# Selective scan and mixture of experts on eight cores: constants of log A and the bias split moved behind chunk 0's normalising, more zero products, six own inputs on TensorE

## The diff under test

Three small constants made from log A and the gate's bias leave the head of ScalarE's program and come behind chunk 0's normalising; VectorE's split of the biases moves likewise, behind chunk 1's first normalising. TensorE runs 18 zero products at the start in place of 12, and then 2 and 4 more between its first steps; it turns the bias ahead of chunk 1's head, and projects B and C of chunk 0 ahead of delta. TensorE makes the inputs of six own units in place of two, GpSimd of ten in place of fourteen; of the near units VectorE makes six in place of five and GpSimd three in place of four. Other states are weighed by GpSimd, and many steps stand before other units. `POOL_U` named all chunks, so that its removal changes nothing.

```diff
--- before.py
+++ after.py
@@ -36,16 +36,15 @@
 H_RING, P_RING = 3, 2
 
 
-PE_INPUT = {'near': (6, 8, 9, 11, 12, 13, 14), 'far': (0, 5, 7, 9, 10, 12, 13, 15), 'own': (9, 15)}
-DVE_INPUT = {'near': (0, 2, 3, 5, 15), 'far': (3, 4), 'own': ()}
-DIAG_ACT = {'near': (13, 14), 'far': (0,), 'own': (9,)}
+PE_INPUT = {'near': (4, 6, 9, 11, 12, 13, 14), 'far': (0, 5, 7, 9, 10, 12, 13, 15), 'own': (2, 3, 9, 12, 13, 14)}
+DVE_INPUT = {'near': (0, 1, 3, 5, 10, 15), 'far': (3, 4), 'own': ()}
+DIAG_ACT = {'near': (13, 14), 'far': (0,), 'own': (2, 3, 9)}
 ACT_AHEAD = 1
-POOL_C = (3, 8, 13, 14)
+POOL_C = (2, 3, 10, 12)
 DIAG_AHEAD = 2
 C_AHEAD, SUM_LAG, WEIGH_LAG, POOL_LAG = 0, 3, 1, 3
-POOL_U = (0, 1, 2, 3)
-
-START_FILL, OWN_FILL, UNIT_FILL = 12, 8, 3
+
+START_FILL, OWN_FILL, UNIT_FILL = 18, 8, 3
 LAST_FILL = (6, 4, 0)
 CHAIN_FILL = {"y": 2, "gated": 0, "xn2": 6, "second": 2, "route": 5}
 BATCHES = ((0, 0, 4), (1, 0, 1), (1, 1, 4), (2, 0, 4), (3, 0, 4))
@@ -55,77 +54,77 @@
 
 STEPS = {
     "pe": {
-        0: [("turn", 0, 0), ("head", 1, 0), ("bias", 0, 0), ("conv", 0, 1), ("turn", 1, 0), ("z", 0, 0), ("br", 0, 0),
-            ("z", 0, 1), ("turn", 2, 0), ("bt", 0, 0)],
+        0: [("fill", 0, 2), ("turn", 0, 0), ("bias", 0, 0), ("fill", 0, 4), ("head", 1, 0), ("conv", 0, 1), ("turn", 1, 0),
+            ("br", 0, 0), ("z", 0, 0), ("z", 0, 1), ("turn", 2, 0)],
         1: [("conv", 1, 1)],
-        3: [("ut", 0, 0), ("z", 1, 0)],
+        3: [("bt", 0, 0), ("ut", 0, 0), ("z", 1, 0)],
         4: [("conv", 2, 1)],
         6: [("z", 1, 1)],
-        8: [("br", 1, 0)],
+        7: [("br", 1, 0)],
         9: [("bt", 1, 0)],
-        10: [("ut", 1, 0)],
-        12: [("z", 2, 0)],
-        13: [("z", 2, 1)],
+        11: [("ut", 1, 0)],
+        12: [("z", 2, 0), ("z", 2, 1)],
         14: [("br", 2, 0), ("ut", 2, 0)],
         15: [("bt", 2, 0)],
-        19: [("turn", 3, 0)],
+        17: [("turn", 3, 0)],
         21: [("conv", 3, 0), ("conv", 3, 1), ("gate", 3, 0)],
         22: [("gate", 3, 1)],
-        23: [("z", 3, 0)],
+        24: [("z", 3, 0)],
         30: [("z", 3, 1)],
         32: [("br", 3, 0)],
         36: [("bt", 3, 0)],
         45: [("ut", 3, 0)],
     },
     "act": {
-        0: [("std", 0, 0), ("norm", 0, 0), ("std", 1, 0), ("bias", 0, 0), ("turn", 0, 0), ("std", 2, 0), ("silu", 0, 0),
-            ("silu", 0, 1), ("turn", 1, 0), ("soft", 0, 0), ("soft", 0, 1), ("std", 3, 0), ("norm", 2, 0)],
+        0: [("std", 0, 0), ("norm", 0, 0), ("std", 1, 0), ("decays", 0, 0), ("turn", 0, 0), ("std", 2, 0), ("bias", 0, 0),
+            ("silu", 0, 0), ("silu", 0, 1), ("turn", 1, 0), ("soft", 0, 0), ("soft", 0, 1), ("std", 3, 0), ("norm", 2, 0)],
         1: [("norm", 2, 1), ("turn", 2, 0), ("silu", 1, 0)],
         2: [("silu", 1, 1), ("silu", 2, 0), ("bt", 0, 0)],
-        6: [("silu", 2, 1), ("soft", 1, 0)],
+        4: [("soft", 1, 0)],
+        6: [("silu", 2, 1)],
         8: [("soft", 1, 1)],
         9: [("std", 4, 0), ("br", 1, 0)],
         13: [("soft", 2, 0)],
-        14: [("soft", 2, 1), ("ut", 2, 0)],
+        14: [("norm", 3, 1), ("soft", 2, 1)],
         15: [("bt", 2, 0)],
-        16: [("norm", 3, 1)],
-        23: [("silu", 3, 0), ("silu", 3, 1), ("gate", 3, 0)],
+        19: [("turn", 3, 0)],
+        23: [("silu", 3, 0), ("silu", 3, 1)],
+        24: [("gate", 3, 0)],
         26: [("gate", 3, 1)],
-        30: [("soft", 3, 0), ("soft", 3, 1)],
+        28: [("soft", 3, 0)],
+        30: [("soft", 3, 1)],
         34: [("part", 3, 0)],
-        38: [("part", 3, 1)],
-        43: [("part", 3, 2)],
-        45: [("sigm", 3, 0)],
-        47: [("ut", 3, 0)],
+        38: [("part", 3, 1), ("sigm", 3, 0)],
+        47: [("ut", 3, 0), ("part", 3, 2)],
     },
     "dve": {
-        0: [("stats", 0, 0), ("bias", 0, 0), ("shift", 0, 0), ("norm", 0, 1), ("stats", 1, 0), ("shift", 1, 0), ("norm", 1, 0),
-            ("head", 1, 0), ("stats", 2, 0), ("stats", 3, 0), ("conv", 0, 0), ("shift", 2, 0), ("norm", 1, 1), ("delta", 0, 0),
-            ("br", 0, 0), ("R", 0, 0), ("shift", 3, 0), ("delta", 0, 1), ("R", 0, 1), ("conv", 1, 0)],
+        0: [("stats", 0, 0), ("shift", 0, 0), ("norm", 0, 1), ("stats", 1, 0), ("shift", 1, 0), ("norm", 1, 0), ("bias", 0, 0),
+            ("stats", 2, 0), ("head", 1, 0), ("shift", 2, 0), ("conv", 0, 0), ("stats", 3, 0), ("norm", 1, 1), ("br", 0, 0),
+            ("delta", 0, 0), ("R", 0, 0), ("delta", 0, 1), ("shift", 3, 0), ("R", 0, 1), ("conv", 1, 0)],
         1: [("conv", 2, 0), ("ut", 0, 0)],
         5: [("delta", 1, 0)],
-        6: [("delta", 1, 1), ("stats", 4, 0)],
-        8: [("R", 1, 0), ("bt", 1, 0)],
-        10: [("shift", 4, 0), ("ut", 1, 0)],
-        11: [("R", 1, 1), ("const", 0, 0), ("halo", 3, 0)],
-        12: [("delta", 2, 0), ("R", 2, 0)],
-        13: [("delta", 2, 1), ("br", 2, 0)],
-        15: [("R", 2, 1), ("norm", 3, 0)],
-        17: [("turn", 3, 0)],
+        6: [("stats", 4, 0), ("delta", 1, 1)],
+        8: [("bt", 1, 0)],
+        9: [("R", 1, 0)],
+        10: [("ut", 1, 0)],
+        11: [("R", 1, 1), ("const", 0, 0), ("delta", 2, 0)],
+        12: [("halo", 3, 0), ("shift", 4, 0)],
+        13: [("R", 2, 0), ("delta", 2, 1), ("R", 2, 1), ("norm", 3, 0), ("br", 2, 0)],
+        14: [("ut", 2, 0)],
         29: [("delta", 3, 0), ("delta", 3, 1)],
         32: [("br", 3, 0)],
         35: [("bt", 3, 0)],
     },
     "pool": {
-        0: [("u", 0, 0), ("experts", 0, 1), ("u", 0, 1)],
-        2: [("experts", 0, 2), ("experts", 0, 3)],
-        5: [("u", 1, 0)],
-        9: [("u", 1, 1)],
-        16: [("u", 2, 0)],
-        17: [("u", 2, 1)],
+        0: [("experts", 0, 1), ("u", 0, 0)],
+        1: [("experts", 0, 2), ("u", 0, 1)],
+        8: [("experts", 0, 3), ("u", 1, 0)],
+        11: [("u", 1, 1)],
+        12: [("u", 2, 0)],
+        16: [("u", 2, 1)],
         35: [("u", 3, 0)],
-        36: [("rest", 3, 0)],
-        42: [("rest", 3, 1), ("u", 3, 1)],
+        37: [("u", 3, 1), ("rest", 3, 0)],
+        41: [("rest", 3, 1)],
     },
 }
 
@@ -472,7 +471,9 @@
                     "z": (delta_made.sem, delta_made.after(c, h + 1)), "br": (br_copied[c], 1),
                     "bt": (bt_copied[c], 1), "ut": (ut_copied[c], 1)}[step]
 
-        pe_jobs = [job for q in sorted(STEPS["pe"]) for job in STEPS["pe"][q]]
+        pe_jobs = [job for q in sorted(STEPS["pe"]) for job in STEPS["pe"][q] if job[0] != "fill"]
+        quiet = [job[0] for job in STEPS["pe"][0]]
+        assert "fill" not in quiet[quiet.index("conv"):] and all(job[0] != "fill" for q in STEPS["pe"] if q for job in STEPS["pe"][q])
 
         def place_free(pe, *job):
 
@@ -775,7 +776,19 @@
                 act.wait_ge(gate_log, 1)
                 s.activation(gate[:], gate[:], ACT.Exp, scale=-1.0).then_inc(gate_made, 1)
 
+            def make_decays():
+
+                load_exp_and_log()
+                act.wait_ge(small_loaded, 16)
+                s.activation(eA[:], log_a, ACT.Exp).then_inc(exp_a, 1)
+                act.wait_ge(exp_a, 1)
+                s.mul(negA[:].rearrange("p h n -> p (h n)"), eA[:], -1.0).then_inc(neg_a, 1)
+                s.mul(neg_bg[:], bg_c, -1.0).then_inc(neg_a, 1)
+                act.wait_ge(neg_a, 2)
+
             def front(step, c, h):
+                if step == "decays":
+                    make_decays()
                 if step == "bias":
                     copy_bias()
                 if step == "std":
@@ -838,12 +851,6 @@
                 last.then_inc(e_made, 1)
 
             load_exp_and_log()
-            act.wait_ge(small_loaded, 16)
-            s.activation(eA[:], log_a, ACT.Exp).then_inc(exp_a, 1)
-            act.wait_ge(exp_a, 1)
-            s.mul(negA[:].rearrange("p h n -> p (h n)"), eA[:], -1.0).then_inc(neg_a, 1)
-            s.mul(neg_bg[:], bg_c, -1.0).then_inc(neg_a, 1)
-            act.wait_ge(neg_a, 2)
             act.wait_ge(ident_made, 2)
             made = 0
             for q in range(len(units)):
@@ -1053,7 +1060,7 @@
                     split_bias()
                 if step == "delta":
                     make_delta(c, h)
-                if step == "u" and c not in POOL_U:
+                if step == "u":
                     make_u(c, h)
                 if step == "R":
                     make_sums(c, h)
@@ -1418,7 +1425,10 @@
             pe.wait_ge(ident_made, 2)
             for q, (part, n, h) in enumerate(units):
                 for step, c, i in STEPS["pe"].get(q, ()):
-                    front(step, c, i)
+                    if step == "fill":
+                        fill(banks[:, 7], i)
+                    else:
+                        front(step, c, i)
                 if by_pe[q]:
                     make_input(q)
                 if part == "own":
```

## What the kernel has to compute

```python
xc = silu(causal_conv4(x) + conv_b)                 # along the tokens, by channel
delta = softplus(xc @ Wd.T + bd); Bm = xc @ Wb.T; Cm = xc @ Wc.T
A = -exp(log_a)
h = exp(A * delta_t) * h + delta_t * xc_t * B_t     # token by token, for each state
y_t = sum over states of h * C_t
out = (y * sigmoid(x @ Wg.T + bg)) @ Wo.T + bo
# then: layernorm, sigmoid scores of 8 experts, the best two of each token,
# square(relu(.)) experts in bfloat16, and the shared expert
```

## Where the time went without the edit

| | us |
|---|---|
| time, median of 3 runs | 259.79 (258.18 to 259.81) |
| time of the profiled execution | 260.08 |
| its span, slowest core | 258.2 (cores: 255.0 to 258.2) |
| busy: TensorE products / VectorE / ScalarE / GpSimd | 207.2 / 194.9 / 147.9 / 111.3 |

### Its profile

How to read it: one execution, slowest core, us unless ns; L and a number is a source line. 1 busy time by engine, 2 the same in 40 slices (tenths; PEclk the granted TensorE clock), 3 DMA queues, 4 the chain that set the end, 5 groups by cost and what they waited for, 6 DMA issues and landing times. The chain is left out here.

```text
span 258.2 us, 3253 instructions; the slowest of 8 cores (255.0 to 258.2 us)
## 1 busy us (share of the span) xinstructions
PE 207.2 (80%) x1073; PEld 132.7 (51%) x1073; DVE 194.9 (76%) x347; ACT 147.9 (57%) x221; POOL 111.3 (43%) x73
## 2 busy tenths in 40 slices
PE   8479546686899557999998974949497999899994
PEld 2233222334487356447688833537265765356563
DVE  2690639893989675989978899999999765353763
ACT  1456477959677096899898944362433013254452
POOL 1110760214641129529999899475963300000000
PEclk9759858779799998999999996879979999999999
DMA  5863299911100086224252223031000000000002
GB/s 133 277 74 55 61 186 159 217 41 41 51 0 3 11 180 223 86 83 151 91 176 86 85 81 107 15 152 53 0 0 0 0 3 0 1 3 0 0 0 85
DMA packets 8497, 19.16 MB, mean 74 GB/s; under 512 B 1056, under 2 KB 3616, under 8 KB 8352
## 3 DMA queue, kind: packets, MB, share of 16 engines
q1 hardware_dynamic: 7328, 15.80, 19.7%
q0 software_dynamic: 1152, 3.15, 8.3%
HBM read 21.31 MB, written 0.79 MB: 86 GB/s over the span
## 5 line engine op out<-in xcount | busy, mean ns | idle before, releaser
L1381 PE MATMUL banks<-diag,uT 128*128 128x128 f32 x400 | 49.8, 283 | 6.7 <-ACT diag L813 2.9
L1381 PEld LDWEIGHTS banks<-diag,uT 128*128 128x128 f32 x400 | 48.0, 197 | 12.2 <-issue 6.0
L1093 DVE SCALAR_TENSOR_TENSOR ring<-banks,ring 128x1024 f32<-128x1024 f32 x32 | 38.0, 1219 | 4.9 <-PE banks L1381 3.4
L634 POOL TENSOR_TENSOR ring<-u,Bb 128x1024 f32<-128x1024 f32 x12 | 29.0, 2439 | 16.2 <-DMA Bb<-bc_far 8.4
L1104 DVE TENSOR_TENSOR_SCAN xin<-banks,h_first,ring 128x512 f32<-128x512 f32 x28 | 34.1, 1263 | 0.0
L637 POOL TENSOR_TENSOR ring<-u_own,Bb 128x1024 f32<-128x1024 f32 x14 | 32.6, 2358 | 2.4 <-DMA Bb<-bc_own 1.4
L837 ACT ACTIVATE banks<-delta_own,negA 128x512 f32<-128x512 f32 x28 | 18.1, 681 | 25.6 <-DVE xin L1104 25.6
L1414 PE MATMUL banks<-still 128*128 128x512 bf16 x93 | 28.9, 441 | 1.1 <-DVE still L901 1.1
L601 POOL TENSOR_TENSOR u<-delta,xc 128x512 f32<-128x512 f32 x6 | 9.2, 1528 | 31.8 <-DVE delta L961 31.8
L1090 DVE SCALAR_TENSOR_TENSOR ring<-banks,ring 128x512 f32<-128x512 f32 x32 | 20.5, 682 | 2.5 <-ACT ring L837 1.7
L833 ACT ACTIVATE banks<-R,negA 128x1024 f32<-128x1024 f32 x16 | 17.6, 1110 | 3.6 <-DVE ring L1093 3.4
(11 more groups left out here) (166 smaller groups left out, 356.8 us busy)
## 6 DMA issues: line engine op xcount, KB each, us to landing
Bb<-bc_far SPq DMA_DIRECT2D x8, 512.0 KB, 3.9
Bb<-bc_own SPq DMA_DIRECT2D x6, 512.0 KB, 3.8
xin<-x SPq DMA_DIRECT2D x3, 512.0 KB, 8.8
wuT<-w_up POOLq DMA_DIRECT2D x4, 384.0 KB, 9.3
wdT<-w_down POOLq DMA_DIRECT2D x4, 384.0 KB, 11.0
Bb<-bc_near SPq DMA_DIRECT2D x3, 512.0 KB, 7.4
xpT<-w_tail SPq DMA_DIRECT2D x1, 1032.0 KB, 8.3
Cb<-bc_own SPq DMA_DIRECT2D x4, 256.0 KB, 4.7
```

What stands on the lines that cost most here:

```text
L634: g.tensor_tensor(sum_in_sbuf(q), u[:, h, a:b], row, ALU.mult).then_inc(input_pool, 1)
L1093: last = v.scalar_tensor_tensor(out=drop, in0=keep, scalar=1.0, in1=drop, op0=ALU.mult, op1=ALU.mult, accum_out=acc[:, 1, h, n:n + 1])
L1381: last = t.matmul(sum_in_psum(q)[:, col:col + P], uT[:, a // P + k, i * P:(i + 1) * P], diag[:, d % DIAGS, k * P:(k + 1) * P], start=True, ...
```

## Timing with the edit

Faster: a run takes 1.4% less time than it did.

| | before | after |
|---|---|---|
| time, median (range) | 259.31 us (258.18 to 259.81, 4 runs) | 255.64 us (254.71 to 256.12, 4 runs) |
| ratio | | 0.986 (95%: 0.9812 to 0.9909) |
| span of the slowest core in the profile | 258.2 us | 254.2 us |

What follows compares the result with a forecast made beforehand. VectorE, full in the own part, was taken to set the end. About 3.5 us from the opening, less about 1 us for a near input and some far waits, was to leave some 3 us: 256.5 us, range 252.5 to 261.0.

Steps and rivals of the forecast that it cites:

- The opening was to give 3.5 us: Opening, a chain into everything behind: earlier normalising and a faster convolution bring about 3.5 us to the near part.
- The wait for the constants: Opening, ahead of chunk 0's logarithm: moving the small constants and three operations away gives up to 1.4 us to the normalising.
- The convolution was to start a little earlier: Opening, TensorE: bias split and four filling products give most back, so the convolution may start only some 0.3 us earlier.
- The zero products were to hold the clock: Opening, TensorE: fillings hold the clock, the convolution's eight products take 3.4 us, not 6.70; 3.3 saved, 2.5 counted.
- The own part was put at 0: Own units: VectorE, busy 14.93 of 15 us, keeps its 16 scans and 12 weighings, so moving inputs gains nothing by itself.
- One near input more on VectorE: Near units: one more input made by VectorE takes about 1 us back from the opening's gain.
- The feared way to slower: Own part: TensorE keeps its low clock, inputs take about 3.9 us, some four scans wait about 1 us each; 263 us.

## Looking back

### Why the prediction was right in its time and wrong in its reasons

The time forecast was 256.5 us (252.5 to 261.0), and 255.64 was measured, 0.986 of the kernel before. But the step that carried the forecast failed, and gains that it did not count hid this, so that the time came out is luck. Its sum did not add up either: 3.5 us won in the opening less 1 us and some more leaves at most 2.5, and 256.5 lies 3.3 under the 259.79 that it started from. The main cause of the gain is two things that the forecast valued at nothing or at a loss: VectorE's add of the state sums no longer runs into GpSimd's products, and VectorE loses waits in the near units. A wait for GpSimd alone, in the kernel before, gave 0.992 (258.22 us against 260.16); the new makers of the near inputs with the steps of units 1 to 9 alone gave 0.9939. Their product is 0.986, the ratio of the whole change, though each has an interval of 0.4% to either side, which leaves room for a smaller gain of the later steps (below).

**The opening was to give 3.5 us and gave nothing.** With the opening put back the changed kernel took 256.05 us, 0.9816 of the kernel before, no slower than with it. Three steps of that term failed.

- *The wait for the constants was to cost up to 1.4 us.* After the change the logarithm of chunk 0 starts 1.8 us behind the start of the first statistics on all eight cores, which is the statistics' own length (1.40 and 0.36 us). Before it did so on five of eight already: there the arrival of x bound it, not the constants. On the other three the constants cost 0.8 to 1.6 us, 1.3 on the core that was read.
- *The convolution was to start a little earlier.* On the slowest core it started at 16.11 us (14.39 on the slowest core of before). Over the eight cores it came 6.5 to 7.8 us behind the logarithm, before 5.9 to 6.5. The convolution needs the head of chunk 1. The bias's transposes, for which TensorE waited 1.5 us on every core, and four zero products, which took 1.89 us on the slowest core at the slow clock, now stand ahead of the head's.
- *The zero products were to hold the clock, so that the eight products take 3.4 us in place of 6.7.* On the slowest core they took 6.58 us. On core 0 the granted clock was 1.00 from 13 to 20 us and they took 3.67 us, and that gained nothing either. Its timeline after, and then before:

```profile
13.10 3.67 PE L1308 MATMUL banks<-xpT,gate 128*128 128x512 f32 x8 [0.72 <-DVE xpT L989]
...
15.88 1.40 DVE L915 BATCH_NORM_STATS2 bnst<-xin 128x6 f32<-128x256 f32 x4
...
17.47 1.03 DVE L932 TENSOR_SCALAR xn<-xin,rstd,shift 128x256 f32<-128x256 f32 x3
...
17.91 1.09 PE L1266 MATMUL banks<-ident,xn 128*128 128x128 f32 x6 [1.13 <-DVE xn L932]
...
19.88 3.01 PE L1327 MATMUL banks<-xc,wf 128*32 128x512 f32 x4 [0.89 <-ACT xpT L708]
...
26.95 0.69 DVE L968 SCALAR_TENSOR_TENSOR delta<-spl,banks 128x512 f32<-128x512 f32 x1 [3.29 <-ACT spl L729]
...
29.18 0.69 DVE L968 SCALAR_TENSOR_TENSOR delta<-spl,banks 128x512 f32<-128x512 f32 x1 [0.22 <-ACT spl L729]
...
29.96 1.27 DVE L980 TENSOR_TENSOR_SCAN R<-one,R,delta 128x512 f32<-128x512 f32 x1
...
31.27 1.30 ACT L850 ACTIVATE banks<-R,negA 128x512 f32<-128x512 f32 x2
```

```profile
13.88 5.29 PE L1301 MATMUL banks<-xpT,gate 128*128 128x512 f32 x8 [1.46 <-ACT xpT L710]
...
23.77 0.69 DVE L961 SCALAR_TENSOR_TENSOR delta<-spl,banks 128x512 f32<-128x512 f32 x1 [4.45 <-ACT spl L728]
...
28.34 0.68 DVE L961 SCALAR_TENSOR_TENSOR delta<-spl,banks 128x512 f32<-128x512 f32 x1
...
29.06 2.40 DVE L973 TENSOR_TENSOR_SCAN R<-one,R,delta 128x512 f32<-128x512 f32 x1
29.11 1.26 POOL L601 TENSOR_TENSOR u<-delta,xc 128x512 f32<-128x512 f32 x1 [0.67 <-DVE delta L961]
...
31.49 1.30 ACT L837 ACTIVATE banks<-R,negA 128x512 f32<-128x512 f32 x2 [1.94 <-DVE R L973]
```

The convolution ends at 16.77 us in place of 19.17. Then TensorE waits for chunk 1's normalising, which VectorE now does behind chunk 3's statistics (15.88; before the change these came ahead of the convolution), and projects B (19.88) ahead of delta. So the first half's delta comes at 26.95 in place of 23.77, and the second half's at 29.18 in place of 28.34: the 2.4 us won are lost and 0.8 more. The near exponential needs the running sum of that second delta. This took 2.40 us before, beside GpSimd's product of delta and x, and 1.27 after, when GpSimd's second product comes later, behind loads of experts (2.39 or 2.40 and 1.27 on all eight cores). So the first near exponential comes at 31.27 in place of 31.49. The new opening thus has a gain of 1.1 us that the forecast did not name, and on this core its other steps lose nearly as much.

**The own part was put at 0 because VectorE is full there, and is worth about 2 us.** With this part alone put back the changed kernel took 258.37 us, 0.9938 of the kernel before in place of 0.986, so it is worth 0.8%. The step overlooked the instruction ahead of the part. The add of the two state sums reads two operands in SBUF; beside GpSimd's unbroken row of products it took 1.90 us, and 0.19 where GpSimd stood still. With states 2 and 3 made by TensorE, GpSimd's next input is that of state 4, whose buffer, one of five, comes free with the last far sum, and the add slips in. The Trainium skill, "SBUF — State Buffer", section "Who interferes with whom", says that a VectorE instruction with two SBUF inputs contends with a GpSimd one that reads SBUF, that the ports they share are an exclusive lock, and that the order of issue decides who blocks. The traces agree: in the row of seven the add starts behind GpSimd's running product on all eight cores and ends 0.04 to 0.06 us behind its end, after 1.89 to 1.91 us on seven of them; with GpSimd made to wait it takes 0.19 us on all eight.

**One near input more on VectorE was to take 1 us back, and the moved steps had no term of their own; the near and far units gave 1.6 to 2.5 us.** With near inputs and all steps from unit 1 on put back, the kernel took 260.02 us, 0.9955. The forecast counted the busy time of the input (1.2 us) and not the waits of VectorE that it and the new order fill. Here is VectorE among the near units before (core 1), and then after (core 3):

```profile
61.15 0.69 DVE L961 SCALAR_TENSOR_TENSOR delta<-spl,banks 128x512 f32<-128x512 f32 x1 [2.42 <-ACT spl L728]
...
64.74 0.69 DVE L961 SCALAR_TENSOR_TENSOR delta<-spl,banks 128x512 f32<-128x512 f32 x1 [1.68 <-ACT spl L728]
65.34 1.40 DVE L908 BATCH_NORM_STATS2 bnst<-xin 128x6 f32<-128x256 f32 x4
```

```profile
58.30 0.69 DVE L1097 SCALAR_TENSOR_TENSOR ring<-banks,ring 128x512 f32<-128x512 f32 x1 [2.22 <-PE banks L1388]
...
59.53 0.68 DVE L968 SCALAR_TENSOR_TENSOR delta<-spl,banks 128x512 f32<-128x512 f32 x1
...
61.35 1.40 DVE L915 BATCH_NORM_STATS2 bnst<-xin 128x6 f32<-128x256 f32 x4
...
63.74 0.69 DVE L968 SCALAR_TENSOR_TENSOR delta<-spl,banks 128x512 f32<-128x512 f32 x1 [0.71 <-ACT spl L729]
```

VectorE waited 2.42 and 1.68 us for the two halves of chunk 1's softplus and did chunk 4's statistics only then. After, it doesn't wait for the first half, and the statistics fill the wait for the second; a wait of 2.22 us for TensorE's new input is the price. Over all near units, in the median of the cores, VectorE's idle time fell from 14.5 to 12.1 us while its busy time rose from 48.7 to 50.1. The moves of softplus and statistics alone, made in the kernel before, left a ratio of 0.998 (0.994 to 1.002), which can't be told from none.

And the makers can't be taken from the orders: with the old makers in the new order nothing was left of the whole gain (259.96 us, 1.0005). GpSimd then made an input ahead of a product that TensorE was waiting for (3.04 us on the slowest core), and beside that input a running sum of VectorE took 2.35 us in place of 1.28. That these two make up all of the 4.2 us that the near and far units lost so is not shown.

The makers with the steps of units 1 to 9 alone brought the near units to 62.1 us, the length that they have after the change (63.6 before), and left the far ones at 53.2, as before. With the later steps too, in the changed kernel, these took 51.8; that a copy of 1.23 us moved from VectorE to ScalarE is likely the reason, and not shown by a run of its own. Alone the later steps brought no gain (261.86 us against 260.69).

**The feared way to slower did not come.** The forecast put 263 us on TensorE making its own inputs at the slow clock. In 150 to 165 us, on the slowest core, the granted clock was 1.00 in place of 0.77, and an input took 1.95 us as before.

### What to carry to other kernels

A small VectorE instruction with two operands in SBUF, between two stages, can take ten times its length while GpSimd works; look for instructions whose busy time is far over that of their size, since no wait is shown beside them, and let GpSimd pause there. Read an opening on all cores before pricing it: what binds on the slowest core, here the constants, may not bind on most others, and a wait put into an engine's queue ahead of the next stage gives the gain away. Where engines run in fixed orders, the maker of an input and the place of a step are one choice: price them together, by the waits of the engine that is nearly full.

### What the runs showed of the hardware

The add of 128x32 numbers took 1.89 to 1.91 us in place of 0.19 on seven of eight cores of the kernel before and on all eight with the own units put back: the excess, 1.71 us, is what was left of GpSimd's running product (on core 1 of before that product ended at 152.33 us and the add at 152.37). On the eighth core of before 0.20 us of the product was left, and the add took 0.25. So one wait added on GpSimd made the kernel 0.8% faster. Running sums of 128x512 numbers on VectorE showed the same: 2.35 to 2.40 us in place of 1.26 to 1.29 beside a product of GpSimd, in the opening of before and with the old makers of the near inputs put back.

And 20 zero products in place of 12 ahead of the first transposes didn't keep TensorE's clock at 2.4 GHz through the opening: on six of eight cores the granted clock fell to half between 11.3 and 13.0 us. On the slowest of them TensorE had idled 2.40 us ahead of the first transposes and 1.53 us ahead of the bias. On cores 0 and 2, where x came earlier and the transposes followed the zero products at 8 us, it stayed full until 20 us, with 1.52 and 1.47 us of idling ahead of the bias. But on core 6, with the transposes at 8 us too and 1.52 us of idling, it fell at 13.0 us; what decided between these cores is not shown.
